# State-space stage: four instead of six diagonal states, the skip term as a TensorE product, delta times input on VectorE

## Time and profile before

| what | value |
|---|---|
| median of 3 runs | 3154.42 us |
| profiled execution, its own time | 3159.36 us |
| its span | 3157.6 us |
| first and last scan of the stage | 97.9 and 900.4 us |
| mean granted TensorE clock, whole span | 0.927 |
| drive by diagonal, TensorE L650 | 1536 matmuls (8 a unit), 206.5 us |
| drive by transpose, TensorE L652 | 1280 (4 a unit), 202.4 us |
| scan, VectorE L523 | 512, mean 1205 ns |
| weighing by C, GpSimd L352 | 512, mean 1317 ns |

### The profile page before, as it was taken

The page is one execution under the profiler, slowest core; times in us unless marked ns, Lnnn a source line. Parts: engine busy times, 40 slices in busy tenths (PEclk is TensorE's granted clock), DMA queues, the critical chain, the costliest instruction groups (busy, mean ns, idle before and its releaser), DMA issues. The chain is left out here.

```text
span 3157.6 us, 58678 instructions
## 1 busy us (share of the span) xinstructions
PE 2698.2 (85%) x18432; PEld 2175.3 (69%) x18433; DVE 2070.4 (66%) x3405; ACT 1638.0 (52%) x4184; POOL 1599.8 (51%) x1473
## 2 busy tenths in 40 slices
PE   5788888888859757999989998699999999289978
PEld 1677777777847416777767777488888888278856
DVE  2798897988955557888888887344444444234455
ACT  1878887888734205888878888311111111033322
POOL 0699998999966534555555554211212121370053
PEclk7899999999979858999999998899999999599989
DMA  3122122212233511111111110321222121565477
GB/s 124 55 84 65 60 82 82 71 53 70 75 107 120 193 28 54 48 48 49 54 49 48 62 41 15 129 63 46 77 78 71 67 77 47 196 206 165 159 237 227
DMA packets 144297, 282.87 MB, mean 90 GB/s; under 512 B 19650, under 2 KB 21186, under 8 KB 143884
## 3 DMA queue, kind: packets, MB, share of 16 engines
q1 hardware_dynamic: 131764, 238.48, 23.2%
q0 software_dynamic: 12256, 40.90, 4.0%
HBM read 188.77 MB, written 90.55 MB: 88 GB/s over the span
## 5 line engine op out<-in xcount | busy, mean ns | idle before, releaser
L352 POOL TENSOR_TENSOR state_out<-state,c_row 128x512 f32<-128x512 f32 x512 | 656.9, 1317 | 68.8 <-DVE state L523 46.1
L523 DVE TENSOR_TENSOR_SCAN state<-decay,drive_ps 128x512 f32<-128x512 f32 x512 | 599.7, 1205 | 89.3 <-PE drive_ps L650 65.5
L1400 POOL TENSOR_TENSOR a_prob<-a_prob,a_inv 128x512 f32<-128x512 f32 x256 | 291.8, 1140 | 299.0 <-DVE a_inv L1597 299.0
L1473 ACT ACTIVATE a_prob<-a_prob,a_top 128x128 f32<-128x128 f32 x1024 | 397.2, 394 | 69.9 <-DVE a_top L1583 68.7
L437 ACT ACTIVATE decay<-delta,a_neg 128x512 f32<-128x512 f32 x512 | 355.3, 715 | 80.1 <-DVE state L523 79.6
L661 PE MATMUL y_ps<-ssm_ident,state_out 128*128 128x128 f32 x2048 | 318.7, 282 | 50.3 <-POOL state_out L352 40.5
L661 PEld LDWEIGHTS y_ps<-ssm_ident,state_out 128*128 128x128 f32 x2048 | 237.5, 144 | 110.0 <-POOL state_out L352 89.5
L2068 ACT CAST f_a_hi<-f_turned 128x512 fp32r<-128x512 f32 x64 | 34.5, 589 | 379.0 <-PE f_turned L2288 379.0
L431 ACT ACTIVATE u_times_b<-delta_xT,bT 128x512 f32<-128x512 f32 x320 | 228.1, 713 | 5.9 <-PE drive_ps L652 5.8
L652 PE MATMUL drive_ps<-ssm_ident,u_times_b 128*128 128x128 f32 x1280 | 202.4, 284 | 24.9 <-ACT u_times_b L431 13.3
L650 PE MATMUL drive_ps<-diag_b,delta_xT 128*128 128x128 f32 x1536 | 206.5, 278 | 7.2 <-issue 4.3
(11 more groups left out here) (362 smaller groups left out, 6765.7 us busy)
## 6 DMA issues: line engine op xcount, KB each, us to landing
c_row<-scratch_c_rows SPq DMA_DIRECT2D x128, 256.0 KB, 3.2
m_x<-scratch_sorted_h SPq DMA_DIRECT2D x72, 256.0 KB, 2.7
scratch_sorted_y<-m_y SPq DMA_DIRECT2D x72, 256.0 KB, 2.3
x_in<-in_x_rows SPq DMA_DIRECT2D x8, 1024.0 KB, 5.8
x_res<-in_x_rows SPq DMA_DIRECT2D x8, 1024.0 KB, 6.5
scratch_x<-x_res SPq DMA_DIRECT2D x8, 1024.0 KB, 5.5
b_x<-scratch_x SPq DMA_DIRECT2D x8, 1024.0 KB, 7.4
scratch_z<-b_z SPq DMA_DIRECT2D x8, 1024.0 KB, 5.2
```

The source lines that it names most:

```text
L352: nc.gpsimd.tensor_tensor(out_n[:, i % RING], state[:, i % RING], c_row[:, n % 4], ALU.mult).then_inc(s["out_done"], 1)
L523: nc.vector.tensor_tensor_scan(state[:, slot], decay[:, slot], drive_ps[bank_of(i)][:], 0.0, ALU.mult, ALU.add).then_inc(s["scan_done"], 1)
L1400: nc.gpsimd.tensor_tensor(prob[:, i], prob[:, i], inv[:, i].rearrange("p (a k) -> p a k", k=1).broadcast_to([P, 4, P]), ALU.mult).then_inc ...
L1473: last = nc.scalar.activation(prob[:, i, k], prob[:, i, k], ACT.Exp, scale=-1.0, bias=top[:, i, k:k + 1], accum_out=sums[:, i, k:k + 1])
```

```diff
-    diag = m.sb("diag_b", [P, 3, TT, P])
+    diag = m.sb("diag_b", [P, 2, TT, P])
-    skip_out = m.sb("skip_out", [P, 2, SEQ])
+    skip_diag = m.sb("skip_diag", [P, KT, P])
-    SCALED = [n for n in range(NSTATE) if n % 3]
-    DIAGONAL = [n for n in range(NSTATE) if n % 3 == 0]
+    SCALED = [n for n in range(NSTATE) if n % 4]
+    DIAGONAL = [n for n in range(NSTATE) if n % 4 == 0]
...
-        def u_of(f, par, j):          # GpSimd
-            pool.wait_ge(s["delta_done"], f * KT + j + 1)
-            at_least(pool, s["misc_full"], f * PIECES)
-            nc.gpsimd.tensor_tensor(u[:, j], delta[:, par, j], gated_h[:, par, j], ALU.mult).then_inc(s["u_done"], 1)
...
-                if more and i in (30, 32, 34, 36):
-                    u_of(b + 1, 1 - par, (i - 30) // 2)
...
+        for j in range(KT):
+            nc.vector.tensor_scalar(skip_diag[:, j], ident[:], skip[:, j:j + 1], None, ALU.mult).then_inc(s["const_set"], 1)
...
+        def u_of(f, par, j):          # VectorE
+            dve.wait_ge(s["delta_done"], f * KT + j + 1)
+            at_least(dve, s["misc_full"], f * PIECES)
+            nc.vector.tensor_tensor(u[:, j], delta[:, par, j], gated_h[:, par, j], ALU.mult).then_inc(s["u_done"], 1)
...
-        def skip_of(b, par, j):
-            at_least(dve, s["skip_summed"], b * KT + j - 1)
-            nc.vector.tensor_scalar(skip_out[:, j % 2], gated_h[:, par, j], skip[:, j:j + 1], None,
-                                    ALU.mult).then_inc(s["skip_done"], 1)
...
-                if i in (10, 11, 18, 19):
-                    skip_of(b, par, (10, 11, 18, 19).index(i))
...
+                    if i in (28, 30, 32, 34):
+                        u_of(b + 1, 1 - par, (i - 28) // 2)
...
-        def sum_skip(b, j):
-            pe.wait_ge(s["skip_done"], b * KT + j + 1)
+        def sum_skip(b, par, j):
             for t in range(TT):
-                last = nc.tensor.matmul(y_ps[t][:, j * P:(j + 1) * P], skip_out[:, j % 2, t * P:(t + 1) * P], ident[:],
-                                        start=False, stop=False, is_transpose=True, skip_group_check=True)
+                last = nc.tensor.matmul(y_ps[t][:, j * P:(j + 1) * P], gated_h[:, par, j, t * P:(t + 1) * P], skip_diag[:, j],
+                                        start=False, stop=False, skip_group_check=True)
...
-                if i in (13, 14, 21, 22):
-                    sum_skip(b, (13, 14, 21, 22).index(i))
+                if i in (14, 15, 21, 23):
+                    sum_skip(b, par, (14, 15, 21, 23).index(i))
```

More of the change, by code:

```diff
@@ L234, in state_space @@
         "scaled_done", "c_stored", "c_in0", "c_in1", "c_in2", "c_in3", "diag_done", "decay_done", "drive_full", "scan_done", "out_done",
-        "skip_done", "skip_summed", "summed", "x_added")}
+        "skip_summed", "summed", "x_added")}
     block = m.ctx.enter_context(nc.Block())
@@ L242, in state_space @@
     CONSTS = 6
-    NCONST = 4
-    SCALED = [n for n in range(NSTATE) if n % 3]
-    DIAGONAL = [n for n in range(NSTATE) if n % 3 == 0]
+    NCONST = 4 + KT
+    SCALED = [n for n in range(NSTATE) if n % 4]
+    DIAGONAL = [n for n in range(NSTATE) if n % 4 == 0]
     def used(b, states, ring, n):
@@ L341, in diag_of @@
                 pool.wait_ge(s["bT_done"], b + 1)
-            at_least(pool, s["drive_full"], used(b, DIAGONAL, 3, n))
-            nc.gpsimd.tensor_tensor(diag[:, k % 3], across_tt(ident[:]), bT[:, par, :, n:n + 1].broadcast_to([P, TT, P]),
+            at_least(pool, s["drive_full"], used(b, DIAGONAL, 2, n))
+            nc.gpsimd.tensor_tensor(diag[:, k % 2], across_tt(ident[:]), bT[:, par, :, n:n + 1].broadcast_to([P, TT, P]),
                                     ALU.mult).then_inc(s["diag_done"], 1)
@@ L361, in step @@
                 diag_of(0, 0, 1)
-                for j in range(KT):
-                    u_of(0, 0, j)
                 rstd_of(1)
@@ L390, in turned_x @@
                 act.wait_ge(s["mod_copied"], f + 1)
-                at_least(act, s["skip_done"], (f - 1) * KT)
+                at_least(act, s["skip_summed"], (f - 1) * KT)
                 at_least(act, s["u_done"], (f - 1) * KT)
@@ L551, in step @@
                     add_soft(0, 0, j)
+                for j in range(KT):
+                    u_of(0, 0, j)
                 for t in range(TT):
@@ L649, in drive @@
                 if n in DIAGONAL:
-                    last = nc.tensor.matmul(out, uT[:, par, t, cols], diag[:, DIAGONAL.index(n) % 3, t], start=True, stop=True)
+                    last = nc.tensor.matmul(out, uT[:, par, t, cols], diag[:, DIAGONAL.index(n) % 2, t], start=True, stop=True)
                 else:
```

## The result

The changed kernel is a little slower. In the first comparison its median over 18 runs is 3161.67 us (3153.78 to 3170.53), that of the kernel before, run beside it, 3155.68 us; the ratio is 1.0017 with a 95% interval of 1.001 to 1.0025. The profiled execution took 3161.91 us, with a span of 3160.1 us, 2.5 us more than that of before. The two medians lie 6.0 us apart; the profiled execution of before (3159.36 us) was 3.7 us slower than its median.

The account below looks back on a forecast made before the run. VectorE (about 96.5 us a sequence with waits) and ScalarE (about 97.5) were taken as bounds; 3.3 us off each of seven sequences, 2 off the last and 1 off pipe filling made 26 us: 3128 us, range 3110 to 3146.

Parts of the forecast that it names:

- GpSimd is relieved of two diagonal matrices and four products a sequence: State-space stage: GpSimd, the fullest engine, loses 7.7 us a sequence, from 93.4 to near 85.7 us.
- VectorE becomes the fullest at about 89.4 us in 100: State-space stage: VectorE swaps four skip products of 1.28 us for four products taken at 1.02 us, from 90.4 us.
- ScalarE's 5.7 us of new work fit into its 8.1 us of waiting for freed decay buffers, and what is left over allows sequences of 97.5 us: State-space stage: eight more scalings of 0.71 us a sequence leave ScalarE 2.4 us of slack, allowing about 97.5 us.
- TensorE spends less on drives, so part of VectorE's waits for them goes: State-space stage: drives cost TensorE 3.6 us less, skip products 1.8 more; some of VectorE's 8.1 us waiting per sequence goes.
- VectorE's busy time plus some 7 us of remaining waits makes a sequence of 96.5 us: State-space stage: VectorE's busy time of about 89.4 us plus some 7 us of waits gives about 96.5 us a sequence.
- 2 us off the last sequence, which weaves in no front: Last sequence of the state-space stage: 2 us saved, against 3.3 us off each of the other seven.
- The way to the other side, ScalarE delivering late where the front is woven in: Where the next front is woven in: near-full ScalarE delivers scaled drives late, about 3170 us; slower by over 0.2%: 0.06.

## Why the prediction was wrong

The forecast was 3128 us, 26 us faster, with 0.87 for faster; the kernel came out at 3161.67 us, 0.17% slower than the one before. The main cause: with four diagonal states the scaled states come three in a row, and the two buffers for the scaled tiles make ScalarE wait for TensorE at every third one. With a third buffer and nothing else changed the kernel took 3142.73 us, its ratio to the kernel before 0.9951 instead of 1.0017, the 73.0 us that the scalings had waited for drives went to 0.0, and the stage ended at 892.3 us instead of 909.8 (907.2 before the change). With the four diagonals as the only change to the kernel before, it took 3169.61 us, 0.35% slower.

- **GpSimd is relieved of two diagonal matrices and four products a sequence.** Right: its busy time fell from 93.4 to 86.7 us in 100. The forecast of 7.7 us a sequence was high: over the stage it came to 5.4 us a sequence (746.0 to 702.6 us in all). The products, once on VectorE, lengthen GpSimd's other work: its 512 weighings were busy for 656.9 us before, 657.1 with the four diagonals alone, 667.2 with the product alone moved, and 665.1 in the changed kernel.
- **VectorE becomes the fullest at about 89.4 us in 100.** Wrong in size. The product takes 0.67 us there, not the 1.02 us taken from the nearest row; the addition that the row came from fell to 0.67 us too. VectorE came to 84.8 us, and GpSimd, at 86.7, stayed the fullest.
- **ScalarE's 5.7 us of new work fit into its 8.1 us of waiting for freed decay buffers, and what is left over allows sequences of 97.5 us.** This is the step that failed. The work did fit: eight more scalings a sequence in the kernel with six diagonals, with nothing else altered, took 3147.14 us where it took 3145.09 without them, with overlapping intervals. But the room was there only as long as ScalarE kept its lead: the waiting meant that ScalarE was as far ahead as its eight decay buffers let it. The change to the list of states put a second, shorter limit on the lead, and the prediction never asked which drives a scaling has to wait for. The wait for freed decay buffers fell from 79.6 to 4.5 us over the stage, and 73.0 us of waiting for drives came up. Without the lead, pieces of the next sequence's front leave ScalarE late; TensorE has them in its order ahead of the next drive and stands (at the projections of delta up to 2.6 us at a time, 0.6 before and 1.0 with the third buffer), so VectorE's scan stands behind it, up to 4.0 us at a time.
- **TensorE spends less on drives, so part of VectorE's waits for them goes.** TensorE's work did fall, from 701.0 to 693.5 us over the stage, but VectorE's waits for drives rose, 65.5 + 8.5 = 74.0 us before, 82.8 + 21.4 = 104.2 us after. Little of that rise is the buffer's: with the third buffer 98.0 us remain. Most came with the skip term, 59.3 us with the product alone moved and 91.2 with the skip term moved as well: VectorE has less work then and stands for drives instead. The skip term done by TensorE brought nothing. With only the product moved to VectorE the kernel took 3142.29 us (ratio 0.9959), and with the skip term moved as well 3145.09 us (0.996).
- **VectorE's busy time plus some 7 us of remaining waits makes a sequence of 96.5 us.** The waits were sized too low. In the kernel before VectorE was idle for 12.5 us a sequence over the stage, 99.8 us in 809.3; in the changed kernel it was 16.9 us, and with the third buffer still 14.7, 117.5 us in 794.4. The work that VectorE lost, 4.1 us a sequence, turned into idle time.
- **2 us off the last sequence, which weaves in no front.** Right in direction, low in size: it went from 85.8 to 81.1 us. It shows what the lighter engines give when nothing of the front is in the order between them.
- **The way to the other side, ScalarE delivering late where the front is woven in.** The place was right and the reason not: it was named as a matter of how full ScalarE is, and given 2 us a sequence and 3170 us. It was 1.1 us a sequence over the six middle ones (613.8 to 620.3 us), net of what the other parts gained, and came from a buffer.

The gain itself was also overrated. Even with the third buffer 16 us came (3142.73 against 3159.0 us beside it), not 26. Relief of the fullest engine came through only in part: with the product moved alone GpSimd lost four products of 1.39 us, and a middle sequence went from 101.7 to 99.9 us. What holds the rest, TensorE's order of front pieces, its granted clock (0.96 over the stage in the changed kernel, 0.97 before, 0.98 with the third buffer) or another of the waits, was not taken apart; that stays open.

## What to carry to other kernels

Waiting for a free buffer on an engine that runs ahead shows its lead. Work can be put there, as the eight scalings that waited for no drive did at almost no cost, but only while the lead stays; and a change of pattern can take the lead away without adding any work. Before changing which items take which path, write down for each item the earlier one whose buffer it needs, and look for the place where that distance gets shorter; a run of three items on a path with two buffers was such a place here. When several engines work through fixed orders that cross, look at who stands behind whom: here a stop of 2 us on ScalarE became one of almost 4 us on VectorE two engines on.

## What the runs showed of the hardware that was not expected

The skip product on VectorE (one input and output in SBUF, 128x512 f32) varies greatly in the kernel before, and so does the addition with two SBUF inputs. The three numbers behind the count are shortest, median and longest in ns:

```profile
L528 DVE TENSOR_SCALAR skip_out<-gated_h,skip_d x32: 453/507/3914, 113.8 to 845.7; 128x512 f32<-128x512 f32 x32
```

```profile
L515 DVE TENSOR_TENSOR delta<-delta,softplus_tmp x32: 665/818/1765, 81.3 to 772.5; 128x512 f32<-128x512 f32 x32
```

In the changed kernel, with the product gone from GpSimd and two diagonal matrices fewer built there, the same addition is even (with the product moved alone its longest is still 1636 ns):

```profile
L508 DVE TENSOR_TENSOR delta<-delta,softplus_tmp x32: 662/666/693, 81.2 to 782.5; 128x512 f32<-128x512 f32 x32
```

But there GpSimd's weighings are longer. These are their groups in two stretches of the changed kernel, 670.2 to 686 us, where VectorE does an addition or a product of two SBUF tiles after nearly every scan, and 613 to 632 us, where it does none (busy time, mean ns of one, idle time):

```profile
L347 POOL TENSOR_TENSOR state_out<-state,c_row 128x512 f32<-128x512 f32 x10 | 15.6, 1564 | 1.2 <-PE y_ps L656 0.6
```

```profile
L347 POOL TENSOR_TENSOR state_out<-state,c_row 128x512 f32<-128x512 f32 x16 | 19.8, 1288 | 0.0
```

In the first stretch the scans, one in 1.71 us, set GpSimd's pace anyway, so the longer weighings need not have cost anything there.

The Trainium skill, "SBUF — State Buffer", section "SBUF: two separate sides", says that VectorE and GpSimd share one pair of SBUF ports, and that a GpSimd instruction and a VectorE instruction in a two-port mode, or one with two SBUF inputs where the GpSimd instruction reads SBUF, shut each other out: the one that starts first keeps the pair for the whole instruction. The slower weighings go with that. The longest skip products last longer than any one weighing, and in the trace they end when GpSimd pauses: those begun at 216.61, 318.09 and 628.99 us took 3.58, 3.71 and 3.69 us and ended 0.28 to 0.29 us after a gapless run of seven weighings had ended. A lock for one instruction alone would have cost at most one weighing, about 1.3 us; here a VectorE instruction stood behind several in a row. No run here varied the port use alone. If it is the cause, the mean of such a row (1276 ns for the skip product, where the shortest took 453) is mostly waiting for the other engine, and taking the instruction away or moving it returns less, or other, time than the row says.
